# A graph network's first level: where the centring product, the last steps, the index arithmetic and nine dense blocks stand

## The edit

Five things change.

1. In TensorE's program of level A, the centring product of the level (line 1055, `slot_a`) comes behind the chain's step of the slot and no longer ahead of it.
2. The last four calls of `slot_a` (the tail of the level's pipeline) stand in the four slots behind the last iso block's, on every engine; before, they came after all slots of the stretch.
3. The gather indices and two factor tables (seven VectorE operations on 125x200) are computed by GpSimd, in eight operations, as soon as all iso blocks' info columns are there. VectorE waits for them before level B, GpSimd needs no semaphore of VectorE's for them.
4. 49 dense blocks, not 46, run ahead of the iso blocks; six more are mixed among the iso blocks, about one after every four.
5. The units beside level G are 15, not 22; beside D they stay 74; the rest, beside C, becomes 17 units less by the unit order. (24 units lie earlier: nine ahead of the iso blocks, fifteen among them.)

```diff
-DENSE_FIRST = 46
-DENSE_MIXED = 0
-BESIDE_D, BESIDE_G = 74, 22
+DENSE_FIRST = 49
+DENSE_MIXED = 6
+BESIDE_D, BESIDE_G = 74, 15
...
         def blocks_due(n):
-            return [a.b for a in ISO if a.place[0] + 2 == n]
+            return [a.b for a in ISO if a.place[0] + 2 == n] + [NI + i for i in range(4) if ISO[-1].place[0] + 3 + i == n]
...
# GpSimd
+            pool.wait_ge(Cn["info"], NI)
+            step(g.tensor_scalar(gfl[:, :], info_r[:, :, 0], 0.0, None, ALU.is_gt))
+            step(g.tensor_scalar(gtmp[:, :], info_r[:, :, 0], -1.0, None, ALU.add))
+            step(g.tensor_tensor(gtmp[:, :], gtmp[:, :], gbase[:, :], ALU.subtract))
+            step(g.tensor_tensor(gtmp[:, :], gtmp[:, :], gfl[:, :], ALU.mult))
+            step(g.tensor_tensor(gtmp[:, :], gtmp[:, :], gbase[:, :], ALU.add))
+            step(g.tensor_copy(gidx[:, :], gtmp[:, :]))
+            step(g.tensor_tensor(w1_t[:, :], info_r[:, :, 2], ew_t[:, :], ALU.mult))
+            step(g.tensor_tensor(d1q_t[:, :], d1_t[:, :], d1_t[:, :], ALU.mult))
             for r in range(2):
                 pool.wait_ge([Cn["s0st0"], Cn["s0st1"]][r], 64 * len(range(r, NI, 2)))
-            pool.wait_ge(s_c, C_ALL)
             all_stored(pool, A_st, NI)
             gather_level(t1_d, B_ga, LB["msg"])
...
# TensorE
             for n in SLOTS_A:
+                with_a(n)
                 for b in blocks_due(n):
                     slot_a(b)
-                with_a(n)
-            for b in range(NI, NI + 4):
-                slot_a(b)
...
# SyncE, ScalarE and VectorE, each
-            for b in range(NI, NI + 4):
-                slot_a(b)
...
# VectorE
             def slot_a(b):
-                if b == NI:
-                    indices()
...
             at_least(dve, LA["rows"], NI)
+            dve.wait_ge(s_idx, I_ALL)
             lagged_slots(slot_b, 5, third)
```

More of the change, by code:

```diff
@@ L299, in build @@
         s_rows = sem("scalar_rows_stored")
+        s_idx = sem("gather_indices")
         F = sems("iso_third", "ld0 ld1 y sq ssum std rstd rows st0 st1")
@@ L871, in gather_level, with step @@
                             .then_inc(ga[k % 4].sem, 16)
+            p = [0]
+            def step(ins):
+                p[0] += 1
+                ins.then_inc(s_idx, 1)
+                pool.wait_ge(s_idx, p[0])
+            pool.wait_ge(Cn["info"], NI)
[7 more added lines that the diff above has]
+            step(g.tensor_tensor(d1q_t[:, :], d1_t[:, :], d1_t[:, :], ALU.mult))
+            assert p[0] == I_ALL
             for r in range(2):
                 pool.wait_ge([Cn["s0st0"], Cn["s0st1"]][r], 64 * len(range(r, NI, 2)))
-            pool.wait_ge(s_c, C_ALL)
             all_stored(pool, A_st, NI)
@@ L1648, in _ @@
             main_slots(chain(MAIN)[0])
[L1651 to L1661, removed]
             def v4(ap):
@@ L2043 @@
 C_INFO = 35
-C_ALL = 42
+I_ALL = 8
 PREP_TWO = 34
```

## What the kernel has to compute

```python
edge_index = jnp.stack([src, dst])
x = _layernorm(x + L0(x, edge_index))               # h = relu(x@W1+b1)@W2; messages h[src]*norm summed by dst; + b2
x = _layernorm(x + L1(x, edge_index, edge_weight))  # two graph convolutions, weighted
x = _layernorm(x + L2(x, src, dst))                 # attention: softmax over the edges of a node
x = _layernorm(x + L3(x, src, dst, edge_attr_32))   # message MLP, sum by dst, update MLP
return x
```

## Where the time went without the edit

| what | value |
|---|---|
| median of 3 runs | 3104.68 us (3100.06 to 3104.74) |
| the profiled execution | 3107.48 us, span 3105.7 us |
| TensorE matmul busy | 2250.3 us, 72% |
| VectorE busy | 1993.7 us, 64% |
| ScalarE busy | 1393.1 us, 45% |
| GpSimd busy | 2164.9 us, 70% |
| gathers through `gidx` from the t_x tables | 600, 806.4 us busy, mean 1344 ns |
| chain that ended last | POOL 41%, issue 17%, PE 16%, DVE 13%, DMA 7% |

### One profiled run, no edit

The page is one execution under the profiler, slowest core; times in us unless marked ns, Lnnn a source line. Parts: engine busy times, 40 slices in busy tenths (PEclk is TensorE's granted clock), DMA queues, the critical chain, the costliest instruction groups (busy, mean ns, idle before and its releaser), DMA issues.

```text
span 3105.7 us, 39571 instructions
## 1 busy us (share of the span) xinstructions
PE 2250.3 (72%) x10732; PEld 1226.8 (40%) x10732; DVE 1993.7 (64%) x3955; ACT 1393.1 (45%) x2555; POOL 2164.9 (70%) x1658
## 2 busy tenths in 40 slices
PE   2778999938777736666688877999476476666665
PEld 1334444424444424544344443444244333333332
DVE  5445688838777746666599995777699543333332
ACT  2666677725444312222355555777343132322232
POOL 7777877778677138888688737888222478888887
PEclk9889999968888857788799988999787587777777
DMA  6997422223555445565345433444366522222221
GB/s 194 287 299 199 94 56 56 56 45 80 121 119 121 97 98 128 131 135 125 80 101 124 108 95 81 103 105 104 77 146 162 130 63 58 54 55 55 55 55 25
DMA packets 619894, 331.63 MB, mean 107 GB/s; under 512 B 535780, under 2 KB 580960, under 8 KB 619677
## 3 DMA queue, kind: packets, MB, share of 16 engines
q1 hardware_dynamic: 546077, 282.42, 35.8%
q0 software_dynamic: 73600, 46.68, 8.8%
HBM read 197.17 MB, written 130.70 MB: 106 GB/s over the span
## 4 chain that ended last, share of the span: by engine, by line
POOL 41%; issue 17%; PE 16%; DVE 13%; DMA 7%; SPq 4%; ACT 1%; DVEq 0%; ACTq 0%; POOLq 0%
POOL g_row L820 26%; POOL x_with_info L827 8%; POOL out_rows L827 7%; DMA x_with_info<-wide 4%; PE pair L1001 3%; PE bank L1021 3%; DVE rT L1639 2%; PE bank L930 2%; DVE ss L1562 2%; DMA l_b<-t_x 1%; PE bank L1055 1%; PE pair L1012 1%; SPq L698 1%; DVE x_r L1616 1%; PE pair L930 1%
## 5 line engine op out<-in xcount | busy, mean ns | idle before, releaser
L820 POOL DMA_INDIRECT g_row<-t_x,gidx x600 | 806.4, 1344 | 339.4 <-issue 181.1
L1238 ACT ACTIVATE hid<-pair,b_up 128x1000 f32<-128x1000 f32 x375 | 406.4, 1084 | 69.5 <-PE pair L1002 68.7
L1022 PE MATMUL bank<-hid,w_dn 128*64 128x500 f32 x750 | 414.0, 635 | 0.0
L1021 PE MATMUL bank<-hid,w_dn 128*64 128x500 f32 x750 | 414.0, 635 | 0.0
L1001 PE MATMUL pair<-xT,w_top 64*128 64x500 f32 x550 | 332.1, 686 | 18.4 <-ACT hid L1238 17.4
L820 POOL DMA_INDIRECT g_row<-x_with_info,src_i x200 | 273.0, 1365 | 95.7 <-issue 54.6
L1002 PE MATMUL pair<-xT,w_bot 64*128 64x500 f32 x550 | 332.6, 687 | 0.0
L820 POOL DMA_INDIRECT g_row<-in_x,dst_i x200 | 265.3, 1327 | 91.1 <-issue 64.6
L820 POOL DMA_INDIRECT g_row<-t_h,gidx x200 | 260.9, 1304 | 93.0 <-issue 76.5
L827 POOL DMA_INDIRECT out_rows<-n_r,fidx x200 | 250.1, 1250 | 64.9 <-issue 60.0
L827 POOL DMA_INDIRECT x_with_info<-info_r,sidx x200 | 241.8, 1209 | 60.9 <-issue 60.9
(11 more groups left out here) (258 smaller groups left out, 5248.4 us busy)
## 6 DMA issues: line engine op xcount, KB each, us to landing
x_in<-in_x_cols SPq DMA_DIRECT2D x100, 250.0 KB
x_with_info<-wide SPq DMA_DIRECT2D x50, 476.0 KB
wide<-in_x SPq DMA_DIRECT2D x50, 448.0 KB
out_rows<-x_r SPq DMA_DIRECT2D x100, 224.0 KB
l_k<-keep_row SPq DMA_DIRECT2D x150, 125.0 KB
l_a<-t_x SPq DMA_DIRECT2D x150, 112.0 KB
l_k<-on_row SPq DMA_DIRECT2D x50, 250.0 KB
t_x<-x_r SPq DMA_DIRECT2D x100, 112.0 KB
```

The costliest lines, as they stand in the source:

```text
L820: return g.indirect_dma_start(out=to, out_offset=None, in_=table, in_offset=bass.IndirectOffsetOnAxis(ap=index[:, tile:tile + 1], axis=0), ...
L1021: T.matmul(run.down[0:D, 0:CH], w_dn[a.stage][:, 0:D], hid[a.b2][:, 0, :], start=True, stop=True)
L1022: T.matmul(run.down[D:128, 0:CH], w_dn[a.stage][:, 0:D], hid[a.b2][:, 1, :], start=True, stop=True)\
L1238: A.activation(hid[a.b2][:, :, :], run.up[a.b2][:, :, 0:CH], ACT.Relu, bias=b_up[:, a.stage:a.stage + 1]).then_inc(Cn["hid"], 1)
```

## Expected

Limits differ by stage: TensorE's stall then GpSimd in level A, GpSimd in level B, VectorE then GpSimd in level C. +5 - 32 - 43 - 15 = -85 us gives about 3020 us, range 2975 to 3065 us.

## Measured

Change in run time: -2.4%.

The changed kernel takes 3027.9 us (median of 4 runs, 3025.95 to 3032.71) against 3104.71 us before (4 runs, 3100.06 to 3108.82): a ratio of 0.9758, 95% interval 0.9737 to 0.978. The profiled execution's span goes from 3105.7 to 3025.7 us, by 80.0 us.

The account below looks back on a forecast made before the run.

Parts of the forecast that it names:

- level A +5: Level A, 376 us for 25 blocks: some 45 us freed, used up again by mixed units, about +5 us.
- the earlier start of level B -32: Level B, 347 us: gathers should start 30 to 35 us earlier and four chunks be fetched ahead, -32 us.
- level C -43: Level C, 398 us: 17 units less leave VectorE some 297 us; GpSimd becomes the limit, about 355 us, -43 us.
- level G -15: Beside level G: seven units leave 224 us, where VectorE is busy 193.74 us, -15 us.
- Three dense blocks more ahead of the iso blocks: 645 to 690 us: TensorE has 8.88 us of work; about 30 us more should fit and cost nothing.
- The stall goes and the pace comes near GpSimd's: Level A: TensorE's 4.04 us stand before each block's centring product should go; GpSimd needs 13.4 us a block; some 45 us freed.
- Fifteen mixed units: Level A: 15 or so mixed units at 3.5 to 4 us use up the freed time, about +5 us.
- The rival that mixed units pay the level's whole slot pace: Level A: VectorE sets the pace, units cost 115 us against 90 gained; about 3130 us; slower by over 0.2%: chance 0.06.
- Level B is paced by GpSimd: Level B, 347 us: GpSimd is the limit, 280.66 us busy plus 0.30 us for each of 200 gathers.
- Levels D and M don't change: Levels D and M: no change in time, no term in the sum.

## Afterwards

### Why the prediction was right, and where its terms were off

The forecast was 3020 us, from four terms: level A +5, the earlier start of level B -32, level C -43, level G -15. Measured were 3027.9 us.

The main cause is the new order of two steps in the first level: TensorE's centring product behind the chain's step, and the level's last four calls in the next slots. Both undone pieces show it. With the product put back ahead of the step alone, the kernel took 3073.47 us in place of 3027.9 and the stretch from the level's first gather to the next level's first gather grew from 428.1 to 468.1 us. With the last calls alone put back behind all slots it took 3048.94 us and that stretch grew to 452.4. And the whole new code with the old split of the dense blocks took 3037.26 us against 3108.68 for the kernel before: 71 of the 80 us without moving one dense block. The moved blocks by themselves are worth little: in the old code alone they gave 3094.4 us, 0.4% (0.9961, interval 0.9948 to 0.9974).

Below, "loop" is the time from the first to the last copy of an iso block's info columns on VectorE (25 blocks, 24 steps), "tail" the time from that last copy to the first gather of level B.

*"Three dense blocks more ahead of the iso blocks fit where TensorE waits for GpSimd and cost nothing": right.* Between 645 and 690 us TensorE was busy for 25.25 us and not 8.88, and the first info copy came at 697.7 us, against 698.7 before.

*"The stall goes and the pace comes near GpSimd's, some 45 us freed": right.* The product waits for VectorE to empty the bank that it writes, and ahead of the chain's step that wait held everything behind it in TensorE's list. It was 97.4 us in 24 blocks before, 10.9 us in 16 after. With the old split the 25 blocks' loop went from 375.8 to 332.2 us, 43.6 less, or 13.8 us a block, near the 13.4 us forecast from GpSimd's 8 gathers of 1.37 + 0.30 us. GpSimd's waits for other engines in level A show it, the two rows of before and then the two of that run (us in total, times, longest):

```profile
POOL g_row L820 <- PE bank L988: 35.3, 15, 5.6
POOL g_row L820 <- DVE info_r L1566: 4.1, 5, 2.9
```

```profile
POOL g_row L819 <- DVE info_r L1578: 1.2, 4, 0.3
POOL g_row L819 <- PE bank L946: 0.3, 1, 0.3
```

In the timeline of that run TensorE now waits for a gather, and GpSimd starts each gather 0.30 us after the one before.

```profile
906.13 1.27 POOL L819 DMA_INDIRECT g_row<-x_with_info,src_i  x1 [0.30 <-issue]
906.35 1.94 PE L993 MATMUL bank<-ident,g_row 125*64 125x125 f32 x16 [5.02 <-DMA g_row<-x_with_info,src_i]
...
907.71 1.27 POOL L819 DMA_INDIRECT g_row<-x_with_info,src_i  x1 [0.30 <-issue]
```

The Trainium skill, "Trainium Architecture — The Big Picture", section "Inside one NeuronCore", says that each engine has its own instruction stream and that engines meet only through semaphores; the trace agrees in that each of TensorE's 24 waits at that place ended with VectorE's step on the bank, 97.4 us in all.

*"Fifteen mixed units at 3.5 to 4 us use that up again, level A about +5 us": right in the sum, a little high in the price.* The loop is 375.5 us after and 375.8 before. From the old split to the new it grew by 43.3 us in the new code and by 44.9 us in the old code, or some 3 us for each of the 15 units (2.9 to 3.2, as one counts 15, or the 14 that stand between the first and the last iso block). The rival that mixed units pay the level's whole slot pace of 7.6 us is refuted by the run with the split alone in the old code.

*"The gathers of the second level start 30 to 35 us earlier": 39.8 us, but from two sources, one not foreseen.* The tail went from 58.0 to 19.5 us. The early calls bring 24.8 us of that. The new split brings about 16 us: 16.3 in the new code (35.8 to 19.5) and 15.7 in the old (58.0 to 42.3). In the tail with the old split VectorE waits for the store of an iso block's rows, and with the new split it doesn't. The waits of VectorE in the tail, first of before, then of the new code with the old split:

```profile
DVE h_r L1570 <- DMA t_x<-x_r: 18.3, 3, 6.7
```

```profile
DVE h_r L1582 <- DMA t_x<-x_r: 16.0, 2, 8.0
```

The waits of SyncE's DMA queue (SPq) in the tail of that second kernel:

```profile
SPq L612 <- DVE rT L1651: 29.0, 2, 17.6
```

SyncE stood up to 17.6 us at the request for a dense block's columns (line 612), until VectorE had used up an earlier block's; the iso rows' stores stand behind that request in its list, and VectorE waited 8.0 us for such a store. That the two hold each other up is read from these rows; a run with the request moved was not made, nor was it settled why the mixed order escapes it. With the new split the longest wait at that request in the tail was 1.2 us in the new code and 6.9 in the old; with the old split it was 17.6 and 18.1. That the index arithmetic on GpSimd adds anything isn't shown: it took 5.78 us there (1073.45 to 1079.78 us), 13 us ahead of the first gather, in place of 2.64 us on VectorE, and no run put it back beside the early calls. With the calls behind all slots the tail was 44.3 us with the arithmetic on GpSimd and 42.3 with it on VectorE (two kernels that differ in the product's place too), so no gain shows there either.

*"Level B is paced by GpSimd, so the earlier start stays": right.* Its stretch is 359.8 us before and 359.9 after, of which 277.82 us are gathers and 60 the 0.30 us behind each of 200.

*"17 units less beside level C, -43 us": -35.2 us.* The mechanism held: GpSimd's 260.87 us plus 60 of issue make 321 of the 343.2 us, and the rest is the 21.59 us that it waits for the last rows. Before, it waited 42.98 us there and lost some 14 us within the level, mostly to VectorE (16.5 us of waits, 0.3 after); those two are all that was gained.

*"Seven units beside level G, -15 us": -10.8 us.* VectorE lost 22 us of work (193.74 to 171.94), but 12.5 us of that came back as waits: VectorE waited 23.3 us for GpSimd's products before and 35.8 after, and GpSimd, for the loads of these 50 products, 190.0 us before and 181.7 after. That the loads now hold the level is read from these waits; no run tested it.

*"Levels D and M don't change": +4.8 and +1.0 us.* In level D the same 200 gathers were busy 263.4 us, not 258.9, and that is nearly all of it; why single gathers got longer there stays open.

The misses cancel (tail 6.5 us better than forecast, loop 5.3 better, C, G and D 16.8 worse), so the sum came within 8 us of the forecast 3020. That it came so near is in part luck: the tail made up for level C with some 16 us of the split that were not foreseen.

### What to carry to other kernels

In an engine's list a step that waits for a slower neighbour belongs behind the steps that others wait for; here moving one product below the chain's step freed 38 to 44 us of a loop of 376 to 414 us without a change of work. Where a pipeline's last steps can run in the slots of what follows, put them there, and look at who waits first afterwards. Work moved into room freed that way costs nearly what it costs elsewhere: the blocks moved took 43 to 45 us of the loop and gave back 16 in the tail and 36 to 42 behind it, so test a split apart from the order.

### What was not expected of the hardware

TensorE's granted clock followed the order of the list. From 690 us to the loop's end its mean share of full speed (1.0 is 2.4 GHz, 0.5 the lower level of 1.2 GHz) was 0.84 before, 0.86 and 0.87 in the two kernels with the product ahead and the new split, and 0.92 and 0.94 in the two with the product behind and either split; the median of one of the product's matmuls was 418 ns before and 273 ns after. With the old split, the loop's matmuls are the same work in both codes, and TensorE was busy with them for 285.64 us before and 258.75 us with the product behind. So part of the 38 to 44 us may be faster matmuls and not the wait itself; the runs don't part the two. The Trainium skill, "TensorE: Matmul & The Clock Gate", section "What's actually happening", says that a gate sets the clock by how busy the engine has been lately, to 1.2 or 2.4 GHz; the trace agrees in direction, 0.84 with the waits and 0.94 without.

GpSimd needed 5.78 us for eight operations of which VectorE did seven in 2.64 us, mostly 0.61 us for a 125x200 product or difference against 0.37. The Trainium skill, "Trainium Architecture — The Big Picture", section "The five engines, in one table", calls GpSimd twice as slow as VectorE in streaming elementwise work; this case shows 1.65 times for that operation and 2.2 for the lot. Here the eight ended 13 us ahead of GpSimd's next work, so they cost nothing that the trace shows.
